# Attention and a mixture of experts on one core: the shared experts' squares on ScalarE, the logits turned inside a first layer, and the gate loads one behind the other

## The edit

The squares of the two shared experts, which GpSimd made as products, become four half squares on ScalarE, put into its order at other places than the high parts and relus around them had. The second half's logits are turned after the first three of the six matmuls of the first layer of shared expert 0's second half, instead of behind all six. The load of the second gate row waits until the first has landed. VectorE makes the low part of the first routed expert before the second gate product, and waits for the first second layer ahead of its first low part.

```diff
@@ SyncE
-            for j in range(3):
-                gates(0, j)
+            gates(0, 0)
+            sp.wait_ge(gate_bc_loaded[0], 16)
+            gates(0, 1)
+            gates(0, 2)
@@ TensorE
-            def layer1(i, j, h):
+            def layer1(i, j, h, between=None):
...
                         k += 1
+                    if between is not None and c == 0:
+                        between()
...
-            layer1(0, -2, 1)
-            turn_logits(1)
+            layer1(0, -2, 1, between=lambda: turn_logits(1))
@@ ScalarE
+            def shared_square_of(e, h):
+
+                toks = slice(h * HALF, (h + 1) * HALF)
+                eng.wait_ge(*((relu_half_done, relu_done)[h], e + 1))
+                ins = eng.activation(act[e % 2][:, toks], hid[:, e, toks], ACT.Square)
+                if h == 1:
+                    ins.then_inc(act_done, 1)
...
             logitT_of(1)
+            shared_square_of(0, 0)
             relu_half_of(0, 1)
+            shared_square_of(1, 0)
             expz_of(1)
+            shared_square_of(0, 1)
+            act_hi_of(0, -2)
             relu_half_of(3, 0)
-            act_hi_of(0, -2)
             relu_half_of(1, 1)
+            shared_square_of(1, 1)
             relu_half_of(2, 1)
@@ VectorE
+            dve.wait_ge(l2_done, 1)
             activation_lo(0, -1)
             dve.wait_ge(gateT_done, 2)
             dve.tensor_copy(gateT[:, HALF:], ps[0:EXPERTS, 7, :]).then_inc(gateT_ready[1], 1)
             gated(0, 0)
+            activation_lo(0, 0)
             gated(0, 1)
-            activation_lo(0, 0)
@@ GpSimd
-            def shared_act(j):
-
-                e = expert(0, j)
-                for h, relu_ready in enumerate((relu_half_done, relu_done)):
-                    pool.wait_ge(relu_ready, e + 1)
-                    toks = slice(h * HALF, (h + 1) * HALF)
-                    last = pool.tensor_tensor(act[e % 2][:, toks], hid[:, e, toks], hid[:, e, toks], ALU.mult)
-                last.then_inc(act_done, 1)
...
-            shared_act(-2)
             pool.wait_ge(act_hi_ready, 1)
             pool.tensor_tensor(act_lo[0][:, :], act[0][:, :], act_hi[0][:, :].bitcast(F32), ALU.subtract).then_inc(act_ready, 1)
             w1_lo_of(0, 2)
-            shared_act(-1)
             w1_lo_of(0, 3)
```

## The computation

```python
x = x + xattn(layernorm(x), ctx, ctx)        # 1024 tokens of 256, 32 query heads, 8 key heads
h = layernorm(x)
s = sigmoid(h @ Wr.T + br)                   # 32 experts in 8 groups of 4
# the 4 best groups (by the sum of their two best), in them the 6 best experts,
# weights divided by their sum and times 2.5 -> gate[token, expert], else 0
moe    = sum over e of gate[:, e] * (square(relu(h @ W1[e].T)) @ W2[e].T)   # 128 hidden units
shared = square(relu(h @ Ws1.T)) @ Ws2.T     # 256 hidden units, no gate
x = x + shared + moe
```

## Baseline

| what | before |
|---|---|
| median time of three runs | 298.08 us |
| the profiled execution: its own time, its span | 297.59 us, 295.8 us |
| TensorE busy (matmuls) | 278.9 us, 94% |
| VectorE, ScalarE, GpSimd busy | 187.3, 191.7, 121.0 us |
| mean granted TensorE clock | 0.994 of full speed |
| TensorE busy from 112 to 116 us, from 124 to 128 us | 2.66 us, 3.44 us |
| TensorE busy from 128 to 140 us | 12.00 us |
| ScalarE's copy of the second logits (L788) | from 100.17 us, 0.59 us |
| last matmul before the second logits are turned (L488) | from 101.13 us, 0.40 us |
| GpSimd's square of half of shared expert 0 (L1295) | from 102.24 us, 1.04 us |
| GpSimd's subtraction of a second-layer weight (L1286) | from 112.54 us, 0.72 us |
| reciprocal of the weight sums, 8 elements (L1152) | 0.20 us |
| three gate loads issued (L284) | first at 119.06 us |
| gate loads from 96 to 140 us, issue to landing | shortest 3.3, median 4.1, longest 5.0 us |

### One profiled run, no edit

How to read it: one execution, slowest core, us unless ns; L and a number is a source line. 1 busy time by engine, 2 the same in 40 slices (tenths; PEclk the granted TensorE clock), 3 DMA queues, 4 the chain that set the end, 5 groups by cost and what they waited for, 6 DMA issues and landing times.

```text
span 295.8 us, 4585 instructions
## 1 busy us (share of the span) xinstructions
PE 278.9 (94%) x1346; PEld 206.3 (70%) x1346; DVE 187.3 (63%) x318; ACT 191.7 (65%) x302; POOL 121.0 (41%) x186
## 2 busy tenths in 40 slices
PE   8598989999998998999999999999999999999985
PEld 6464545555445776788888888888888888888784
DVE  3998976778738796375635635635635635637953
ACT  4477886778784556386576576576576576579710
POOL 3775896556253162262332332332332332332700
PEclk9889999999999999999999999999999999999999
DMA  5920000000002002574444344444444444563103
GB/s 167 246 65 3 0 2 2 0 0 0 0 26 84 0 20 53 163 247 158 143 144 142 142 142 142 135 149 142 141 142 142 142 142 142 166 243 107 38 7 135
DMA packets 16830, 30.05 MB, mean 102 GB/s; under 512 B 2384, under 2 KB 11728, under 8 KB 16688
## 3 DMA queue, kind: packets, MB, share of 16 engines
q1 hardware_dynamic: 16672, 29.69, 30.8%
q10 hardware_dynamic: 144, 0.20, 0.2%
HBM read 28.70 MB, written 1.18 MB: 101 GB/s over the span
## 4 chain that ended last, share of the span: by engine, by line
PE 68%; DVE 15%; issue 5%; ACT 4%; POOL 4%; DMA 2%; ACTq 0%; POOLq 0%; DVEq 0%
PE ps L488 25%; PE ps L515 23%; PE ps L387 5%; PE ps L356 4%; DVE shift L945 3%; PE ps L376 3%; PE ps L525 3%; PE ps L337 1%; ACT probs L647 1%; DMA gate_bc<-gate_scratch 1%; DMA x_all<-x_in 1%; DVE k_pad L1177 1%; DVE probs L1167 1%; POOL q_lo L1314 1%; POOL w_lo L1280 1%
## 5 line engine op out<-in xcount | busy, mean ns | idle before, releaser
L1170 DVE TENSOR_TENSOR act<-probs,gate_bc 128x1024 f32<-128x1024 f32 x28 | 34.8, 1242 | 73.7 <-ACT probs L710 66.1
L1280 POOL TENSOR_TENSOR w_lo<-w_raw,w_hi 128x256 fp32r<-128x256 f32 x32 | 31.7, 991 | 59.4 <-ACT w_hi L688 59.4
L488 PE MATMUL ps<-xT_hi,w_hi 128*128 128x512 f32 x128 | 51.0, 398 | 0.6 <-POOL w_lo L1280 0.6
L1286 POOL TENSOR_TENSOR w_lo<-w_raw,w_hi 128x256 fp32r<-128x256 f32 x34 | 29.8, 878 | 52.3 <-ACT w_hi L697 49.7
L488 PE MATMUL ps<-xT_lo,w_hi 128*128 128x512 f32 x128 | 50.6, 396 | 0.0
L488 PE MATMUL ps<-xT_hi,w_lo 128*128 128x512 f32 x128 | 50.6, 396 | 0.0
L1179 DVE TENSOR_TENSOR act_lo<-act,act_hi 128x1024 fp32r<-128x1024 f32 x29 | 49.5, 1706 | 0.0
L945 DVE TENSOR_REDUCE shift<-ps 128x4 f32<-128x512 f32 x64 | 42.5, 680 | 9.0 <-PE ps L356 8.4
L515 PE MATMUL ps<-act_hi,w_hi 128*128 128x512 f32 x120 | 47.0, 392 | 0.0
L515 PE MATMUL ps<-act_lo,w_hi 128*128 128x512 f32 x120 | 47.0, 392 | 0.0
L515 PE MATMUL ps<-act_hi,w_lo 128*128 128x512 f32 x120 | 46.7, 389 | 0.0
(11 more groups left out here) (146 smaller groups left out, 405.4 us busy)
## 6 DMA issues: line engine op xcount, KB each, us to landing
gate_bc<-gate_scratch SPq DMA_DIRECT2D x30, 512.0 KB, 3.4
w_raw<-w_in SPq DMA_DIRECT2D x68, 128.0 KB, 2.1
v_all<-v_in SPq DMA_DIRECT2D x1, 1024.0 KB, 9.8
krep<-gate_scratch SPq DMA_DIRECT2D x2, 512.0 KB, 4.8
x_all<-x_in SPq DMA_DIRECT2D x1, 768.0 KB, 5.1
out<-x_all SPq DMA_DIRECT2D x3, 256.0 KB, 2.1
krep<-krep_in SPq DMA_DIRECT2D x4, 144.0 KB
x_all<-x_in SPq DMA_DIRECT2D x1, 256.0 KB, 3.2
```

What stands on the lines that cost most here:

```text
L488: last = pe.matmul(ps[:, bank, :], w[:, c, :], xt[:, c, toks], start=k == 0, stop=k == 3 * C - 1)
L1170: dve.tensor_tensor(act[p][:, :], hid[:, slot, :], gates, ALU.mult).then_inc(act_done, 1)
L1280: pool.tensor_tensor(lo[:, :, :], w1_raw[j % 2][:, :, :], hi[:, :, :].bitcast(F32), ALU.subtract) \
```

## Expected

TensorE runs without a gap in the expert loops, so its two waits ahead of them decide: gates 0.15 us later, gap before expert 5 0.55 us less, sum -0.4 us, giving 297.7 us (296.9 to 298.7).

## Timing with the edit

Run time went up by 1.1%.

The changed kernel takes 301.81 us (median of six runs, 301.21 to 302.31) where the kernel before takes 298.38 us (six runs, 297.54 to 299.42): slower by a ratio of 1.0114, 95% interval 1.0091 to 1.0137. The time lies outside the range of the prediction, on the other side.

What follows compares the result with a forecast made beforehand.

Steps and rivals of the forecast that it cites:

- The stage and the wait that sets it: Ahead of the expert loops, TensorE's 1.34 us idle before the gates' transposes, behind VectorE's routing chain, was named as deciding.
- The exponential comes 0.8 us later: On ScalarE, behind the relu and one more half square: second exponential at about 103.8 instead of 102.96, costing the chain 0.8 us.
- The routing chain gets 0.65 us back from GpSimd: In VectorE's routing chain: 0.45 us back at the 8-element tensor-scalar, perhaps 0.2 elsewhere; gates only 0.15 us later.
- Gate loads one behind the other, worth 0.55 us: Before expert 5: first load lands after 3.3 us instead of 4.4, GpSimd's subtraction under 1.2 us, the 0.56 us gap closes.
- The second gate load lands later, but its product has slack of several microseconds: At the second gate product on VectorE: the later load was claimed to be covered by slack, with no cost in the sum.
- The strongest way to the other side, 298.7 us: None of the exponential's delay comes back, the gap before the transposes grows 0.8 us, the gate load gives only 0.2.

## Afterwards

### Why the prediction was wrong

The prediction was 297.7 us (296.9 to 298.7), slightly faster; measured were 301.81 us against 298.38, slower by 1.14% (interval 0.91 to 1.37). The main cause is that the routing chain on VectorE, which TensorE waits for, now runs its group scores just behind a GpSimd subtraction of 2.46 us. A minimum of 32 elements, 0.18 us of work, took 2.40 us, because it started 0.11 us after that subtraction and ended within 0.05 us of it. In the kernel before, the group scores ended at 105.80 us and the subtraction began at 105.78. With the subtraction held back until the group scores were done, and all else as changed, the kernel took 298.31 us, level with the kernel before (ratio 1.0004, 0.998 to 1.0028).

The Trainium skill, "SBUF — State Buffer", section "Who interferes with whom", states this as a rule: a VectorE instruction with two SBUF inputs contends with a GpSimd instruction that reads SBUF, and the one that issues second is blocked fully. The traces agree: 2.40 us for the minimum with two inputs, 0.64 us for eight MAX8 with one input, beside the same subtraction.

Point by point:

- **The stage and the wait that sets it.** Right. TensorE's wait for the gates before their transposes was named as the place, and it is where the time went: 1.34 us before, 3.64 after.
- **The exponential comes 0.8 us later.** The mechanism was right: the last three matmuls, the relu behind them and one more half square stand ahead of it. Against the router's start it moved by 0.88 us, and on the span's clock by 0.48, since the whole stage began 0.40 us earlier. That gain the prediction did not have: GpSimd's first half square had held a 4-element operation of the second normalisation for 0.93 us, and without it that operation took 0.16.
- **The routing chain gets 0.65 us back from GpSimd.** This is the step that failed. The prediction looked only at what GpSimd's moved work would stop disturbing, and that came: the 8-element tensor-scalar and the mask's two operations together gave back 1.05 us (by the spacing of the starts: 0.51, 0.46 and 0.08). It did not put the shifted chain against the new times of GpSimd's longest instruction, though it had computed the first shift itself. It put the cost of new meetings at nothing, without a reason, and they cost 2.21 us at the minimum and 0.42 at the operation two behind it. Instead of 0.65 us back, the chain lost 1.56.
- **TensorE's clock.** Not in the prediction, whose own worst case of 298.7 us had a wait of about 2.1 us. Behind the wait of 3.64 us the granted clock was 0.50, the lower of the two levels (1.2 against 2.4 GHz), from about 115.5 to 119 us, and cost 1.35 us. With 14 matmuls in the wait whose result nothing uses, the clock stayed at 1.00, the transposes took 1.05 us and the kernel 300.30 us, the minimum still held for 2.40 us. The Trainium skill, "TensorE: Matmul & The Clock Gate", section "What's actually happening", says that the clock follows how busy the engine has been. The traces agree: the same transposes took 1.05 us at the full clock and 1.89 behind the long wait.
- **Gate loads one behind the other, worth 0.55 us.** The mechanism was right and the size was not: from its issue to the first gate product the load took 4.01 us in place of 4.36, where 3.3 was forecast, GpSimd's subtraction took 1.41 us where under 1.2 was forecast, and the gap before expert 5 fell by 0.37 us. With this part alone in the kernel before, the time was 298.32 us (ratio 1.0001, 0.9981 to 1.0021), which neither shows nor excludes a gain of that size.
- **The second gate load lands later, but its product has slack of several microseconds.** A second, smaller step that failed. In the kernel before, the low part of the second routed expert ended 1.56 us before its second layer began. With this part of the change alone (the gate loads one behind the other, and VectorE's first low part ahead of the second gate product) it ended 0.15 us before, TensorE paused there for 0.17 us, and the stretch from expert 5 to the last first layer took 146.67 us in place of 146.43. The changed kernel has the same pause (146.63 us). So 0.2 of the 0.37 us are lost again; how much of that is the later load and how much the order on VectorE no run separates.
- **The end of the kernel.** Not in the prediction. TensorE's last wait was 0.84 us before and 1.18 after. It was 1.18 us too in the two kernels that lack the change of the gate loads, with the squares moved alone and with the logits turned alone, and it goes with the last gate load: 3.39 us from issue to its product in the kernel before, 3.75 in the changed one and in these two 3.77 and 3.80. Why that load took longer is not settled by these traces. As each kernel has one trace, and that of the kernel before is of an execution of 297.59 us, near its fastest, this may be scatter between executions and not the change.
- **The strongest way to the other side, 298.7 us.** It had the right place and too small a size: it held that nothing would come back, not that the chain could lose more.

The sum by the traces is 0.48 (exponential) + 1.56 (chain) + 1.35 (clock) - 0.33 (gap before expert 5 and what stands around it) + 0.57 (0.20 in the loop, at the second routed expert, and 0.37 around the last wait) = 3.63 us, where the spans differ by 3.6 and the medians by 3.4.

No single part of the change is to blame for the hold. The squares on ScalarE alone took 298.98 us (ratio 1.0034) with one operation held for 2.40 us; the logits turned inside the first layer, alone, took 304.87 us (ratio 1.0231) with five held in a row, because GpSimd then still has its own squares to do behind the subtraction. The whole change with the exponential put ahead of the relu and the half square took 297.17 us (ratio 0.9978, 0.9954 to 1.0001).

### What to carry to other kernels

Before a chain of small two-input operations on VectorE is shifted, even by a few tenths of a microsecond, lay its new times over GpSimd's long instructions: each one it meets can add that instruction's whole length, and the shift itself decides. An expected relief from contention is to be checked against new meetings with the same care. And where TensorE waits for that chain, a wait that grows past the one seen in the profile can cost twice, once as idle time and once through the clock behind it; in these traces the clock stayed at 1.00 behind a wait of 2.77 us and was at 0.50 behind one of 3.64.

A small difference between two traces is to be looked for in all the others before it is given a cause. The last wait of 1.16 us in the kernel with the gate loads alone, against 0.84 before, looks like their price, and stands in two kernels that lack them.

### What the runs showed of the hardware that was not expected

- VectorE and GpSimd took turns. With the logits turned inside the first layer and nothing else changed, five consecutive operations of about 0.2 us each were held for 2.28, 0.77, 1.08, 0.96 and 0.67 us, each to about the end of the GpSimd instruction then running; between two of GpSimd's instructions exactly one of VectorE's got through.
- Operations with one tensor input were held too: a tensor-scalar of 8 elements took 0.67 us against 0.17, one of 64 elements 0.71 us against 0.20 and one of 128 elements 0.97 us against 0.23, beside a running GpSimd instruction, while eight MAX8 took 0.64 us beside a subtraction and 0.64 with GpSimd idle.
- GpSimd's long subtraction took 2.38 to 2.46 us in every run, whether it held a VectorE operation or none.
